# Abs without its factor on ScalarE, a two-operation maximum on VectorE, in the FP8 rounding of a decoder layer

**Profiler page.** One profiled execution on the slowest core, in us unless ns is written; L12 is line 12 of the kernel. 1 busy time (PEld: TensorE's weight loads), 2 busy tenths in 40 slices (PEclk: granted clock), 3 DMA queues, 4 the chain that ended last, 5 costly groups with the idle time before them and its releaser, 6 DMA issues.

```text
span 249.2 us, 4563 instructions; the slowest of 8 cores (244.9 to 249.2 us)
## 1 busy us (share of the span) xinstructions
PE 209.0 (84%) x1668; PEld 160.9 (65%) x1668; DVE 165.4 (66%) x372; ACT 84.3 (34%) x165; POOL 97.3 (39%) x119
## 2 busy tenths in 40 slices
PE   7469596989999989999979999999999998760703
PEld 2145254567677978779767989878787786640401
DVE  5685779699977656638558843504677577879581
ACT  2212444120334754457011443711521234432211
POOL 1503486457698887634230160130212233223000
PEclk9858757699999999999997999999999999996575
DMA  4847796344717746790411200010000000000000
GB/s 122 225 135 227 216 280 133 99 134 120 164 68 197 199 94 183 192 197 27 115 27 44 62 0 7 0 24 11 1 3 1 3 0 5 0 16 16 0 18 16
DMA packets 24340, 21.07 MB, mean 85 GB/s; under 512 B 16358, under 2 KB 20302, under 8 KB 24318
## 3 DMA queue, kind: packets, MB, share of 16 engines
q1 hardware_dynamic: 23774, 19.34, 29.4%
q0 software_dynamic: 544, 1.44, 2.2%
HBM read 15.74 MB, written 4.51 MB: 81 GB/s over the span
## 4 chain that ended last, share of the span: by engine, by line
PE 54%; DVE 22%; POOL 6%; DMA 5%; SPq 5%; issue 5%; ACT 3%; DVEq 0%; ACTq 0%; POOLq 0%
PE slot L535 13%; PE slot L633 9%; PE slot L610 7%; DMA QA<-in_wqkT 3%; PE slot L696 3%; PE slot L559 3%; SPq L512 2%; PE slot L776 2%; PE slot L591 2%; PE slot L582 2%; DVE rope L1229 2%; DVE rope L1230 2%; DVE ffn L1135 2%; PE slot L563 1%; PE slot L621 1%
## 5 line engine op out<-in xcount | busy, mean ns | idle before, releaser
L633 PE MATMUL slot<-wo,attn_outT 128*100 128x256 f32 x128 | 28.4, 380 | 0.0
L633 PEld LDWEIGHTS slot<-wo,attn_outT 128*100 128x100 f32 x128 | 21.1, 167 | 6.1 <-issue 0.2
L610 PE MATMUL slot<-V,probs 101*100 101x68 f32 x256 | 24.7, 251 | 0.0
L610 PEld LDWEIGHTS slot<-V,probs 101*100 101x100 f32 x256 | 24.3, 168 | 0.6 <-issue 0.3
L1031 POOL TENSOR_TENSOR rope_sums<-rope 128x200 f32<-128x200 f32 x20 | 13.7, 685 | 27.4 <-DVE rope L1230 26.8
L535 PE MATMUL slot<-xT_lo,wqk_hi 128*128 128x200 f16 x80 | 23.1, 289 | 0.0
L535 PE MATMUL slot<-xT_hi,wqk_hi 128*128 128x200 f16 x80 | 23.1, 289 | 0.0
L535 PE MATMUL slot<-xT_hi,wqk_lo 128*128 128x200 f16 x80 | 23.0, 288 | 0.0
L1018 POOL TENSOR_TENSOR rstd<-var_eps,half 100x1 f32<-100x1 f32 (+1 forms) x10 | 5.9, 586 | 36.5 <-DVE var_eps L1184 36.5
L696 PE MATMUL slot<-bias_pick,bias_rows 64*128 64x200 f16 x40 | 11.3, 282 | 10.4 <-DVE wqk_lo L1147 8.1
L559 PE MATMUL slot<-maskM,idb 100*100 100x400 bf16 x48 | 17.1, 356 | 1.5 <-DMA XK<-xsplit 1.5
(11 more groups left out here) (194 smaller groups left out, 532.4 us busy)
## 6 DMA issues: line engine op xcount, KB each, us to landing
rotated_qk<-split SPq DMA_DIRECT2D x20, 200.0 KB, 2.1
QA<-rotated_qk SPq DMA_DIRECT2D x32, 100.0 KB, 2.9
wo<-in_woT SPq DMA_DIRECT2D x8, 256.0 KB, 3.8
QA<-in_wqkT SPq DMA_DIRECT2D x6, 256.0 KB, 7.8
maskT_m<-in_maskT SPq DMA_DIRECT2D x2, 625.0 KB
XK<-in_wqkT SPq DMA_DIRECT2D x4, 256.0 KB, 6.2
KA<-rotated_qk SPq DMA_DIRECT2D x8, 100.0 KB, 3.4
ffn_rows<-in_w_down SPq DMA_DIRECT2D x2, 352.0 KB, 3.4
```

The source lines that it names most:

```text
L610: ins = pe.matmul(tile(at, *t)[0:T, n // 4, (n % 4) * W:(n % 4) * W + W], PR[kind][:, p, n * T:(n + 1) * T], v, start=True, stop=True)
L633: ins = pe.matmul(tile(at, *t)[0:T, 0, 0:D], OT[kind][:, c, :], w[:, c, :], start=(c == 0), stop=(c == n - 1))
```

**Old kernel.**

| what | value |
|---|---|
| time, median of 3 runs | 250.43 us (249.51 to 250.55) |
| the profiled execution's own time | 251.01 us |
| its span, slowest core (5) | 249.2 us |
| spans of the 8 cores | 244.9 to 249.2 us |
| TensorE matmul busy | 209.0 us (84%) |
| VectorE busy | 165.4 us (66%) |
| ScalarE busy | 84.3 us (34%) |
| GpSimd busy | 97.3 us (39%) |

**Computes.**

```python
def _fp8(x): return x.astype(jnp.float8_e4m3fn).astype(jnp.float32)
def _reorder_quantize_x(x, idx):
    scale = jnp.max(jnp.abs(x)) / GLOBAL_DIV
    xr = (x / scale)[:, idx]
    scale_x = jnp.max(jnp.abs(xr), axis=1, keepdims=True) / FP8_MAX
    return _fp8(xr / scale_x), scale_x, scale
...
qx, sx, sc = _reorder_quantize_x(xf, up_reorder_index)
g = _qlinear(qx, sx, sc, w_gate, up_reorder_index, out_idx=down_reorder_index)
u = _qlinear(qx, sx, sc, w_up, up_reorder_index, out_idx=down_reorder_index)
t = jax.nn.silu(g) * u
qt, st, sct = _reorder_quantize_x(t, down_reorder_index)
y = _qlinear(qt, st, sct, w_down, down_reorder_index)
...
x = x + attn(_layernorm(x)); x = x + xattn(_layernorm(x), ctx); x = x + ffn(_layernorm(x))
```

**Modification.**

`yM` and `tM` are now taken by ScalarE as plain absolute values, as soon as the centred rows (`xn_rdy[3]`) or the product (`t_rdy`) are there. VectorE's maximum multiplies by the factor `kMy` or `kMt` first, as one instruction with two operations. The wait for GpSimd's power moves from ahead of the centring to ahead of the scale `sx`, which, like `st`, is formed behind the sum `s`; `G` and `D` wait for these scales. The unit `D` of group 1, sequence 0 goes behind `tq` of sequence 1.

```diff
--- before.py
+++ after.py
@@ -128,8 +128,8 @@
     (1, ('V', 'c', 1, 0)), (1, ('S', 'c', 1, 1)), (1, ('qT', 0)), (0, ('D', 0)), (1, ('V', 'c', 1, 1)),
     (0, ('tT', 1)), (1, ('G', 0)), (1, ('U', 0)), (1, ('h', 0)), (1, ('OT', 'c', 1, 0)), (1, ('Y', 'c', 1, 0)),
     (1, ('ln', 3, 1)), (0, ('D', 1)), (1, ('hk', 0)), (1, ('nrm', 3, 1)), (1, ('tq', 0)), (1, ('y', 1)),
-    (1, ('tT', 0)), (1, ('qT', 1)), (1, ('G', 1)), (1, ('U', 1)), (1, ('h', 1)), (1, ('hk', 1)), (1, ('D', 0)),
-    (1, ('tq', 1)), (1, ('tT', 1)), (1, ('D', 1)),
+    (1, ('tT', 0)), (1, ('qT', 1)), (1, ('G', 1)), (1, ('U', 1)), (1, ('h', 1)), (1, ('hk', 1)), (1, ('tq', 1)),
+    (1, ('D', 0)), (1, ('tT', 1)), (1, ('D', 1)),
 )
 
 NARROW_TILES = ("xT", "qk", "v", "mT", "OT", "Y", "ctxT", "xq", "xk", "xv", "qT", "tT", "D", "turn rows",
@@ -911,10 +911,10 @@
                 elif what == "y":
 
                     b = unit[1]
-                    wait_at(act, yk_rdy, g, G, b + 1)
+                    wait_at(act, xn_rdy[3], g, G, b + 1)
                     if g or b:
                         act.wait_ge(q_rdy, job_at[(g, ("y", b - 1)) if b else (g - 1, ("y", G - 1))])
-                    act.activation(yM, XN[3][:, b, :], ACT.Abs, scale=kMy[:, b:b + 1]).then_inc(abs_rdy, 1)
+                    act.activation(yM, XN[3][:, b, :], ACT.Abs).then_inc(abs_rdy, 1)
                 elif what == "qT":
                     wait(act, filled(at, *unit))
                     act.activation(qT.rearrange("p c t -> p (c t)"), tile(at, *unit)[:].bitcast(F16)[:, 0, 0:CD * T],
@@ -925,15 +925,15 @@
                     act.activation(th, gs, ACT.Tanh, scale=0.5).then_inc(th_rdy, 1)
                 elif what == "tq":
 
-                    b = unit[1]
-                    wait_at(act, tk_rdy, g, G, b + 1)
-                    act.activation(tM, us, ACT.Abs, scale=kMt[:, b:b + 1]).then_inc(abs_rdy, 1)
+                    wait_at(act, t_rdy, g, G, unit[1] + 1)
+                    act.activation(tM, us, ACT.Abs).then_inc(abs_rdy, 1)
                 elif what == "D" and (g, unit[1]) not in FAST:
 
                     b = unit[1]
                     wait(act, filled(at, *unit))
                     if b == 0:
                         wait_at(act, out_st, g, 16 * G, 0)
+                    wait_at(act, tk_rdy, g, G, b + 1)
                     act.activation(OUT[:, b, :], tile(at, *unit)[0:T, 0, 0:D], ACT.Copy,
                                    scale=st_[:, b:b + 1]).then_inc(free_sem(at, *unit), 1)
                 elif what == "tT":
@@ -1127,10 +1127,11 @@
                 dve.wait_ge(hi_rdy, hi_at[at] + 1)
                 dve.tensor_tensor(out, src, hi, ALU.subtract).then_inc(free_sem(at, *unit), 1)
 
-            def round_rows(g, job, x, k, m, s):
-
-                dve.wait_ge(abs_rdy, job)
-                step(dve.tensor_scalar(m, m, SUB, None, ALU.max))
+            def round_rows(g, at, x, k, kM, m, s):
+
+                settled(g)
+                dve.wait_ge(abs_rdy, job_at[at])
+                step(dve.tensor_scalar(m, m, kM, SUB, ALU.mult, ALU.max))
                 settled(g)
                 dve.scalar_tensor_tensor(out=s, in0=x, scalar=k, in1=m, op0=ALU.mult, op1=ALU.add).then_inc(qs_rdy, 1)
 
@@ -1186,8 +1187,8 @@
                     n = unit[1]
                     x = (X1, X2, X3)[n - 1][i]
                     parts = range(G) if n == 1 else unit[2:]
-                    wait_at(dve, ln_rstd[n], g, *((1, 1) if n == 1 else (G, unit[2] + 1)))
                     if n < 3:
+                        wait_at(dve, ln_rstd[n], g, *((1, 1) if n == 1 else (G, unit[2] + 1)))
                         for b in parts:
                             ins = dve.tensor_scalar(XN[n][:, b, :], x[:, b, :], mv[n][:, b, 0:1], rstd[n][:, b:b + 1],
                                                     ALU.subtract, ALU.mult)
@@ -1196,17 +1197,16 @@
 
                         b = unit[2]
                         c = slice(b, b + 1)
-                        step(dve.scalar_tensor_tensor(out=XN[3][:, b, :], in0=x[:, b, :], scalar=mv[3][:, b, 0:1],
-                                                      in1=mask_u[0:T, :], op0=ALU.subtract, op1=ALU.mult))
                         settled(g)
+                        dve.scalar_tensor_tensor(out=XN[3][:, b, :], in0=x[:, b, :], scalar=mv[3][:, b, 0:1],
+                                                 in1=mask_u[0:T, :], op0=ALU.subtract, op1=ALU.mult).then_inc(xn_rdy[3], 1)
+                        wait_at(dve, xn_rdy[3], g, G, b + 1)
                         step(dve.tensor_reduce(ry[:, c], XN[3][:, b, :], AX.X, ALU.max, apply_absolute_value=True))
                         settled(g)
                         step(dve.reciprocal(rry[:, c], ry[:, c]))
                         settled(g)
+                        step(dve.tensor_scalar(kMy[:, c], rry[:, c], FP8_MAX * 2.0 ** 20, None, ALU.mult))
                         step(dve.tensor_scalar(ky[:, c], rry[:, c], FP8_MAX, None, ALU.mult))
-                        step(dve.scalar_tensor_tensor(out=sx[:, c], in0=ry[:, c], scalar=1.0 / FP8_MAX, in1=rstd[3][:, c],
-                                                      op0=ALU.mult, op1=ALU.mult))
-                        dve.tensor_scalar(kMy[:, c], rry[:, c], FP8_MAX * 2.0 ** 20, None, ALU.mult).then_inc(yk_rdy, 1)
                 elif what == "xT" and unit[1] == 1:
                     hi, lo = (xT1[k][:].rearrange("p c n -> p (c n)") for k in range(2))
                     lo_of(at, unit, lo, ps[:, 0, 0:CD * N], hi)
@@ -1302,13 +1302,18 @@
                     stand(dve)
                 elif what == "y":
                     b = unit[1]
-                    round_rows(g, job_at[at], XN[3][:, b, :], ky[:, b:b + 1], yM, yS)
+                    c = slice(b, b + 1)
+                    round_rows(g, at, XN[3][:, b, :], ky[:, c], kMy[:, c], yM, yS)
+                    wait_at(dve, ln_rstd[3], g, G, b + 1)
+                    dve.scalar_tensor_tensor(out=sx[:, c], in0=ry[:, c], scalar=1.0 / FP8_MAX, in1=rstd[3][:, c],
+                                             op0=ALU.mult, op1=ALU.mult).then_inc(yk_rdy, 1)
                     if (g, b) in FAST:
                         dve.wait_ge(qs_rdy, job_at[at])
                         dve.tensor_tensor(yq[:, b, :], yS, yM, ALU.subtract).then_inc(q_rdy, 1)
                 elif what == "G":
 
                     b = unit[1]
+                    wait_at(dve, yk_rdy, g, G, b + 1)
                     wait(dve, filled(at, *unit))
                     dve.scalar_tensor_tensor(out=gs.rearrange("p (k n) -> p k n", k=2), in0=ps[0:T, :, 0:FH],
                                              scalar=sx[:, b:b + 1], in1=sgu_bc[0:T, 0].rearrange("p (k n) -> p k n", k=2),
@@ -1337,19 +1342,21 @@
                     settled(g)
                     step(dve.reciprocal(rrt[:, c], rt[:, c]))
                     settled(g)
+                    step(dve.tensor_scalar(kMt[:, c], rrt[:, c], FP8_MAX * 2.0 ** 20, None, ALU.mult))
                     step(dve.tensor_scalar(kt[:, c], rrt[:, c], FP8_MAX, None, ALU.mult))
-                    step(dve.scalar_tensor_tensor(out=st_[:, c], in0=rt[:, c], scalar=1.0 / FP8_MAX,
-                                                       in1=sx[:, c], op0=ALU.mult, op1=ALU.mult))
-                    dve.tensor_scalar(kMt[:, c], rrt[:, c], FP8_MAX * 2.0 ** 20, None, ALU.mult).then_inc(tk_rdy, 1)
                 elif what == "tq":
                     b = unit[1]
-                    round_rows(g, job_at[at], us, kt[:, b:b + 1], tM, tS)
+                    c = slice(b, b + 1)
+                    round_rows(g, at, us, kt[:, c], kMt[:, c], tM, tS)
+                    dve.scalar_tensor_tensor(out=st_[:, c], in0=rt[:, c], scalar=1.0 / FP8_MAX, in1=sx[:, c],
+                                             op0=ALU.mult, op1=ALU.mult).then_inc(tk_rdy, 1)
                     if (g, b) in FAST:
                         dve.wait_ge(qs_rdy, job_at[at])
                         dve.tensor_tensor(tq, tS, tM, ALU.subtract).then_inc(q_rdy, 1)
                 elif what == "D" and (g, unit[1]) in FAST:
 
                     b = unit[1]
+                    wait_at(dve, tk_rdy, g, G, b + 1)
                     wait(dve, filled(at, *unit))
                     wait_at(dve, out_st, g, 16 * G, 0)
                     dve.scalar_tensor_tensor(out=OUT[:, b, :], in0=ps[0:T, 0, 0:D], scalar=st_[:, b:b + 1], in1=sd_bc[0:T, :],
```

**Effect.** The kernel now needs 1.2% less time.

The changed kernel takes 246.75 us (median of 4 runs, 245.99 to 248.33), against 250.22 us (249.51 to 250.55) for the kernel before with one more run: a ratio of 0.988, with an interval of 0.9838 to 0.9921, or 2.0 to 4.1 us. In some executions one die runs at a lower clock and takes longer; they are left out of all ratios and of all means over cores.

What follows compares the result with a forecast made beforehand. No engine is full where the change acts; chains of short VectorE steps with hand-overs to ScalarE, GpSimd and TensorE set the end. Terms -0.95 - 0.9 - 0.5 + 0.3 = about -2.0 us gave 248.4 us, range 247.3 to 249.8.

Steps and rivals of the forecast that it cites:

- The last block: Last block: Abs runs beside VectorE's reduction, so the maximum starts about 238.85 instead of 239.80, 0.95 us off the path.
- the output unit that had filled the gap: Last block: it moves behind `tq(1,1)`, where VectorE waits for TensorE anyway, so it costs nothing.
- The wait for the power: Earlier blocks: centring no longer waits for GpSimd's power; 0.9 us before the second group's gate product, 0.5 at 176.40.
- The price: Two-operation maximum: 0.06 us more each, on the path about five times (201, 214, 228, the end), 0.3 us.
- the strongest way to the other side: Maximum at half pace, about 1.5 us in all; with 0.9 and 0.5 swallowed by TensorE, 251.0 us; no own chance given.
- The small scale products: VectorE's scale products: only moved, with no price counted.
- from the sum to the time: Whole kernel: the sum of about -2.0 us gives 248.4 us, range 247.3 to 249.8.

**Why the prediction was wrong, though its sum came near.**

**The main cause of the gain.** On every core the change takes 1.9 us from the part of the kernel that it can reach: from VectorE's addition near 170 us to the end, called the stretch here, it is 75.2 to 75.4 us before and 73.3 to 73.5 after, and a second run of the changed kernel gave 73.3 to 73.5 again. Two causes carry it: VectorE no longer waits for GpSimd's power before it centres rows, and in the last block ScalarE's Abs runs beside the row maximum. With the wait put back and all else changed, the stretch was 75.5 us and the kernel as slow as before (ratio 1.0007); with the later wait alone it was 74.4 us (ratio 0.9955).

**What made the two look inseparable.** In both of these runs VectorE's centring near 223 us started at the same time as GpSimd's addition of an output, 0.03 to 0.05 us ahead by the record, and took 1.03 to 1.05 us instead of 0.48. With that set aside, the later wait is worth some 1.45 us and the rest of the change some 0.35 (estimates from these stretches and the 0.55 and 0.57 us of the collision), 1.8 of the 1.9. In the changed kernel the two starts are 0.12 us apart and the centring takes 0.48 us. The prediction had no such term; that the changed kernel escapes the collision is luck.

**The last block: right.** The prediction took 0.95 us off the path between the last row maximum and the rounding, since Abs no longer needs the factor, less 0.06 for the dearer maximum. From the start of that reduction to the sum `s` behind the rounding the changed kernel is 0.93 us shorter. It also held that the output unit that had filled the gap must move: with that unit alone put back, 0.7 us of the gain was lost (stretch 74.1 us).

**The wait for the power: right in place, too small once.** The prediction had at most 0.6 us, and counted 0.5, at 176 us, because TensorE had idled 0.61 us for the eviction behind it. It was 0.8: from the start of the last score matmul to that of the transpose it was 0.94 us before and 0.17 after. The idle time in brackets begins at the modelled end of a pipelined matmul and here was less than what could be won. At 210 us it counted 0.9, and the centring of the second group's first rows came 0.96 us earlier; 0.2 of that went back at once, as the centring, now beside GpSimd's product of 1.68 us, took 0.70 us instead of 0.48.

**The price: right for one maximum, too small in sum.** The two-operation maximum costs 0.58 us for 704 elements and 0.35 for 256, that is 0.06 to 0.07 more, as estimated. That it runs at half the pace (0.9 and 0.45 us), the strongest way to the other side, is out. But the changed kernel gives back 0.21 us between 184 and 206 us (times of the kernel before), 0.38 between 211 and 220, 0.22 between 220 and 233 and 0.06 behind the last sum, 0.9 in all where 0.3 had been counted. Five maxima make 0.3 of it and the slow centring 0.22. The small scale products were held to be only moved, at no price; the one for the down product, now behind the sum, puts off VectorE's next instruction by 0.07 us at two places on the path. Some 0.2 us is not put down to an instruction. The two misses, wins of 2.8 us where 2.35 were counted and prices of 0.9 for 0.3, cancel: that 1.9 came so near the forecast of 2.0 is luck too.

**The step that failed: from the sum to the time.** The prediction took 2.0 us from one median, 250.43 us, and set the lower end of its range only 1.1 us below the time it forecast, with no term for the scatter of the slowest core. The time is that of the slowest of eight cores, and before the change acts these are 3 to 4 us apart (the addition near 170 us came at 169.6 to 173.8 us in the profiled execution before, at 168.3 to 171.7 after), with no one core always last. Both medians of the first comparison lay to the outer side. The kernel before had 250.22 us there, and 249.82 in 57 later executions in the usual state; the changed one had 246.75 in four (245.99 to 248.33) and 247.82 in six more. So the two were 3.5 us apart the first time and 2.0 the second. The two ratios (0.988 with an interval of 0.9838 to 0.9921, and 0.9894 with 0.9847 to 0.994) both lie lower than the 0.9924 that 1.9 us makes; the second interval holds it, the first ends just short. The spans of all cores, which scatter less than the slowest, narrow the rest: in the second comparison their mean was 246.0 us for the kernel before (37 executions) and 243.8 for the changed one (6), 2.2 us apart with an uncertainty of some 0.14. So of the 3.5 us 1.9 is shown as the change's, most of what is left is scatter of the slowest core, and a gain of some 0.3 us in the mean core stays open.

**The rival for that rest.** In the kernel before TensorE idles 1.3 us near 212 us, in the changed one 0.7. Behind the longer gap the granted clock fell from full to half, from 2.4 to 1.2 GHz, on 3 of the 24 profiled cores of kernels that have it, and each such core lost 1.5 to 1.8 us; of the 32 profiled cores with a gap of 0.6 or 0.7 us none fell. With the gap stretched to 5.1 us all eight fell, with six idle matmuls in it none of eight. The Trainium skill, "TensorE: Matmul & The Clock Gate", section "What's actually happening", puts these two levels down to a gate that follows how busy the engine has been; these runs agree. But the kernel with the gap filled was no faster than before (ratio 1.002, 0.9991 to 1.0049), so the falls cannot be worth more than 0.2 us of the median there. A mean clock as low as that of the fallen cores stood on 28 of 456 cores of the kernel before and on none of 80 of the changed one; at 1.7 us each that is 0.1 us in the mean core, an estimate. The falls may be a part of the 0.3 us left open, and do not explain the 3.5.

**What to carry to other kernels.**

A wait that stands ahead of work which does not need its value belongs behind that work, and a scaling on one engine that waits for a reduction on another can be folded into the next instruction of the reducing engine, if that keeps its pace: here that cost 0.06 us and took a hand-over of 1 us off the path. After such a move, look which instructions of VectorE and GpSimd now start together: one such pair cost 0.57 us here, nearly a third of the gain. Move the filler out of the gap together with the wait, or it takes the gain (0.7 of 0.9 us here). Where a time is that of the slowest of eight cores, compare the stretch that the change can reach, core by core; it told 1.9 us within 0.2, where a few medians told anything from 2.0 to 3.5.

**What the runs showed of the hardware.**

- Two-input instructions of VectorE and GpSimd on SBUF delay each other, and 0.1 us of shift decides which one pays. VectorE's centring of 100x256 took 0.46 to 0.49 us where GpSimd did not hold it up, 0.70 beside GpSimd's product of 1.68 us, and 1.03 or 1.05 where GpSimd's addition was recorded to start 0.03 to 0.05 us behind it; its sum of the same width took 1.79 us where GpSimd's subtraction of 1.66 us had started 0.15 us before. With 0.08 or 0.12 us of lead for VectorE, GpSimd's addition took 0.98 or 0.94 us for 0.72. The ends are regular, on all cores of all these runs: where VectorE paid, its instruction ended 0.28 us behind GpSimd's, whatever the lead (as 213.91 and 213.63 with the gap made longer); where GpSimd paid, its addition ended 0.58 to 0.59 us behind VectorE's centring. So the one that pays waits for the other's end, and does not run beside it at a lower pace. The Trainium skill, "SBUF — State Buffer", section "Who interferes with whom", says that a VectorE instruction with two SBUF inputs contends with a GpSimd instruction that reads SBUF, that the shared port pair is an exclusive lock, and that issue order decides who blocks. The fixed ends agree with a lock. By the recorded starts the order does not agree where VectorE led by 0.03 to 0.05 us and paid all the same; a lead as small as that in the record did not tell which of the two pays.
- A maximum with a factor from a tile as a first operation runs at the pace of the plain one: 0.58 against 0.52 us for 704 elements, 0.35 against 0.29 for 256, so 0.06 us for each instruction at either width.
- ScalarE's Abs without a factor from a tile is shorter by 0.09 us at either width: 0.79 against 0.88 us for 704 elements, 0.42 against 0.51 for 256.
